# A four-layer graph network on eight cores: new step lists, contiguous weight blocks, extra dummy matmuls

### What does this kernel compute?

```python
def _L0(x, adj, ...):
    weight = adj * exp(query @ key.T)
    return (weight / weight.sum(2)) @ value
def _L1(x, adj, ...):
    x = relu(adj @ (x @ W1) + b1)
    x = relu(adj @ (x @ W2) + b2)
    return adj @ (x @ W3) + b3
def _L2(x, adj, ...):
    h = layer_norm(relu(hypergraph_conv(x, adj, W1, b1))) * gamma + beta
    return hypergraph_conv(h, adj, W2, b2) + x
def _L3(x, adj, ...):
    scores = q @ k.T * SCALE * (2 * adj)      # 8 heads of 32
    return (softmax(scores) @ v) @ Wo.T + bo

x = _layernorm(x + _L0(x, adj, ...))
x = _layernorm(x + _L1(x, adj, ...))
x = _layernorm(x + _L2(x, adj, ...))
x = _layernorm(x + _L3(x, adj, ...))
```

### Which lines change?

All five step lists are new; the steps themselves are the same, but for three more calls of keep_busy. On TensorE the steps of streams 0 and 1 now often stand together, as do those of 2 and 3. The weight array in DRAM was one matrix of 128 rows, of which each load took some columns; now each load's block is stored on its own, one after the other, in one piece. The groups of dummy matmuls hold 6, 3, 3 and 3 matmuls instead of one group of 6. The beginnings of the lists:

```diff
     "PE": [
-        ("keep_busy", 0), ("set_att", 0), ("gram", 0), ("set_vec", 0), ("set_down", 0), ("gram_turn", 0), ("gram", 1),
-        ("att_v", 0), ("set_wo", 0), ("gram_turn", 1), ("att_t", 0), ("att_v", 1), ("att_scores", 0), ("att_t", 1),
-        ("gram", 2), ("gram", 3), ("att_scores", 1), ("gram_turn", 2), ("att_out_high", 0), ("att_out", 0),
+        ("keep_busy", 0), ("keep_busy", 1), ("keep_busy", 2), ("gram", 0), ("set_att", 0), ("set_vec", 0),
+        ("gram", 1), ("keep_busy", 3), ("gram_turn", 0), ("set_down", 0), ("gram_turn", 1), ("att_v", 0),
+        ("att_v", 1), ("set_wo", 0), ("att_t", 0), ("gram", 2), ("att_t", 1), ("gram", 3), ("gram_turn", 2),
+        ("att_scores", 0), ("att_scores", 1), ("att_v", 2), ("att_out_high", 0), ("gram_turn", 3),
...
     "DVE": [
-        ("set_reps", 0), ("incidence", 0), ("set_rep", 0), ("incidence", 1), ("degrees", 0), ("set_vec", 0),
-        ("set_column", 0), ("gram_scale", 0), ("rest_att", 0), ("rest_Wv0T", 0), ("degrees", 1), ("gram_scale", 1),
-        ("set_down", 0), ("set_wo", 0), ("incidence", 2), ("incidence", 3), ("att_exp", 0), ("degrees", 2),
+        ("set_reps", 0), ("incidence", 0), ("incidence", 1), ("degrees", 0), ("set_rep", 0), ("gram_scale", 0),
+        ("incidence", 2), ("set_vec", 0), ("set_column", 0), ("rest_att", 0), ("degrees", 1), ("rest_Wv0T", 0),
+        ("gram_scale", 1), ("set_down", 0), ("set_wo", 0), ("incidence", 3), ("degrees", 2), ("gram_scale", 2),
...
     "POOL": [
-        ("x_rest", 0), ("x_rest", 1), ("x_bias", 0), ("x_rest", 2), ("v0_rest", 0), ("x_bias", 1), ("v0_rest", 1),
-        ("e0_rest", 0), ("adj_rest", 0), ("e0_rest", 1), ("x_rest", 3), ("adj_rest", 1), ("x0_stats", 0),
+        ("x_rest", 0), ("x_rest", 1), ("v0_rest", 0), ("v0_rest", 1), ("x_rest", 2), ("x_rest", 3),
+        ("e0_rest", 0), ("e0_rest", 1), ("x_bias", 0), ("x_bias", 1), ("v0_rest", 2), ("x_bias", 2), ("x0_stats", 0),
...
     "SP": [
-        ("load_bv3", 0), ("load_folded", 0), ("load_adjT", 0), ("load_folded", 1), ("load_adjT", 1), ("load_Wv0T", 0),
-        ("load_WdownT", 0), ("load_xT", 0), ("load_xT", 1), ("load_WoT", 0), ("load_rows", 0), ("load_x", 0),
-        ("load_W3", 0), ("load_xT", 2), ("load_adjT", 2), ("load_adjT", 3), ("load_xT", 3), ("load_x", 1),
-        ("load_W2", 0), ("load_x", 2), ("load_WupT", 0), ("load_x", 3), ("load_Wqk3T", 0), ("load_adj", 0),
+        ("load_bv3", 0), ("load_adjT", 0), ("load_folded", 0), ("load_adjT", 1), ("load_folded", 1),
+        ("load_adjT", 2), ("load_Wv0T", 0), ("load_WdownT", 0), ("load_xT", 0), ("load_xT", 1), ("load_WoT", 0),
+        ("load_rows", 0), ("load_adjT", 3), ("load_xT", 2), ("load_xT", 3), ("load_W2", 0), ("load_WupT", 0),
+        ("load_x", 0), ("load_x", 1), ("load_Wqk3T", 0), ("load_x", 2), ("load_x", 3), ("load_W3", 0),
...
@@ -370,15 +373,18 @@
             at = {n: width(WEIGHTS[:i]) for i, n in enumerate(names + ["end"])}
             ends = {n: at[m] for n, m in zip(names, names[1:] + ["end"])}
 
+            def block_of(begin, end):
+                return A["weights"][P * begin:P * end].rearrange("(p n) -> p n", p=P)
+
             def load(first, last):
-                columns = A["weights"][:, at[first]:ends[last]]
+                columns = block_of(at[first], ends[last])
                 place = biases[:] if first == "bq0" else split[:, at[first] - at["W1"]:ends[last] - at["W1"]]
                 sp.dma_start(place, columns).then_inc(weights_in[last], 16)
 
             def load_folded(o):
                 size = width(FOLDED) // C
                 begin = at["Wqk0"] + o * size
-                sp.dma_start(folded[:, o * size:(o + 1) * size], A["weights"][:, begin:begin + size]).then_inc(folded_in[o], 16)
+                sp.dma_start(folded[:, o * size:(o + 1) * size], block_of(begin, begin + size)).then_inc(folded_in[o], 16)
 
             def load_xT(s):
                 sp.dma_start(xT[s][:], A["xT"][s]).then_inc(xT_in[s], 16)
@@ -445,7 +451,7 @@
 
             def keep_busy(s):
                 pe.wait_ge(fill_ready, 1)
-                for _ in range(6):
+                for _ in range(6 if s == 0 else 3):
                     mm(bank(0, 0), fill[:, 0:P], fill[:])
 
 
@@ -1361,10 +1367,15 @@
     }
     weights = np.concatenate(
         [w[name].reshape(c, P, m).transpose(1, 0, 2).reshape(P, c * m) for name, c, m in WEIGHTS], axis=1)
+    at = {name: width(WEIGHTS[:i]) for i, (name, _, _) in enumerate(WEIGHTS + [("end", 0, 0)])}
+    ends = dict(zip([name for name, _, _ in WEIGHTS], list(at.values())[1:]))
+    half = width(FOLDED) // C
+    spans = [(at[first], ends[last]) for first, last in LOADS] + [(at["Wqk0"] + o * half, at["Wqk0"] + (o + 1) * half) for o in range(C)]
+    blocks = np.concatenate([weights[:, begin:end].reshape(-1) for begin, end in sorted(spans)])
     rows = np.stack([v["L0_gnn_Wv_b"], v["L1_gnn_b3"], v["L2_gnn_b2"], v["L3_gnn_bo"]])
     xT = x.reshape(CORES, n, GB, P, C, P).transpose(0, 1, 5, 4, 2, 3).reshape(CORES, n, P, C, N2)
     split = {"x": grouped(x), "xT": np.ascontiguousarray(xT), "adj": grouped(adj), "adjT": grouped(adj.transpose(0, 2, 1))}
-    shared = {"weights": np.ascontiguousarray(weights), "rows": rows}
+    shared = {"weights": blocks, "rows": rows}
     cores = [{f"in_{k}": a for k, a in {**{k: a[core] for k, a in split.items()}, **shared}.items()} for core in range(CORES)]
 
     nc = bacc.Bacc("TRN2", target_bir_lowering=False, num_devices=CORES)
```

More of the change, by code:

```diff
@@ L72 @@
 ORDER = {
-    "PE": [("keep_busy", 0), ("set_att", 0), ("gram", 0), ("set_vec", 0), ("set_down", 0), ("gram_turn", 0), ("gram", 1),
-        ("att_v", 0), ("set_wo", 0), ("gram_turn", 1), ("att_t", 0), ("att_v", 1), ("att_scores", 0), ("att_t", 1),
-        ("gram", 2), ("gram", 3), ("att_scores", 1), ("gram_turn", 2), ("att_out_high", 0), ("att_out", 0),
-        ("att_v", 2), ("gram_turn", 3), ("att_out_high", 1), ("att_out", 1), ("att_t", 2), ("att_v", 3), ("gcn_ax", 0),
-        ("att_scores", 2), ("att_t", 3), ("gcn_ax", 1), ("gcn_1_high", 0), ("gcn_1", 0), ("att_scores", 3),
[7 rows of a table removed]
[L85 to L94, removed]
[8 rows of a table removed]
@@ L103 @@
-    "DVE": [("set_reps", 0), ("incidence", 0), ("set_rep", 0), ("incidence", 1), ("degrees", 0), ("set_vec", 0),
-        ("set_column", 0), ("gram_scale", 0), ("rest_att", 0), ("rest_Wv0T", 0), ("degrees", 1), ("gram_scale", 1),
-        ("set_down", 0), ("set_wo", 0), ("incidence", 2), ("incidence", 3), ("att_exp", 0), ("degrees", 2),
-        ("gram_scale", 2), ("degrees", 3), ("att_exp", 1), ("gram_scale", 3), ("att_out", 0), ("x0_means", 0),
-        ("x0_stats", 0), ("att_out", 1), ("x0_norm", 0), ("x0_means", 1), ("x0_stats", 1), ("rest_W1", 0),
-        ("gcn_ax", 0), ("x0_norm", 1), ("rest_W2", 0), ("rest_W3", 0), ("att_exp", 2), ("gcn_ax", 1), ("rest_WupT", 0),
[6 rows of a table removed]
-        ("gcn_2a", 3), ("hyper_down", 0), ("hyper_x", 2), ("hyper_y", 0), ("gcn_3s", 3), ("hyper_out", 0),
[21 rows of a table removed]
@@ L137 @@
-    "ACT": [("high_att", 0), ("x_high", 0), ("high_Wv0T", 0), ("gram_turn", 0), ("x_high", 1), ("att_v", 0),
-        ("adj_high", 0), ("gram_turn", 1), ("v0_high", 0), ("x_high", 2), ("adj_high", 1), ("att_t", 0), ("att_v", 1),
-        ("v0_high", 1), ("att_exp", 0), ("att_t", 1), ("x_high", 3), ("e0_high", 0), ("att_exp", 1), ("gram_turn", 2),
-        ("high_W1", 0), ("e0_high", 1), ("high_W2", 0), ("att_v", 2), ("high_W3", 0), ("v0_high", 2), ("gram_turn", 3),
-        ("att_t", 2), ("att_v", 3), ("gcn_ax", 0), ("high_WupT", 0), ("v0_high", 3), ("att_exp", 2), ("att_t", 3),
[8 rows of a table removed]
-        ("y2_high", 1), ("high_WoT", 0), ("mha_q", 0), ("hyper_x", 3), ("mha_k", 0), ("mha_v", 0), ("y2_high", 2),
[8 rows of a table removed]
@@ L159 @@
-    "POOL": [("x_rest", 0), ("x_rest", 1), ("x_bias", 0), ("x_rest", 2), ("v0_rest", 0), ("x_bias", 1), ("v0_rest", 1),
[13 rows of a table removed]
-    "SP": [("load_bv3", 0), ("load_folded", 0), ("load_adjT", 0), ("load_folded", 1), ("load_adjT", 1), ("load_Wv0T", 0),
-        ("load_WdownT", 0), ("load_xT", 0), ("load_xT", 1), ("load_WoT", 0), ("load_rows", 0), ("load_x", 0),
-        ("load_W3", 0), ("load_xT", 2), ("load_adjT", 2), ("load_adjT", 3), ("load_xT", 3), ("load_x", 1),
-        ("load_W2", 0), ("load_x", 2), ("load_WupT", 0), ("load_x", 3), ("load_Wqk3T", 0), ("load_adj", 0),
-        ("load_adj", 1), ("load_adj", 2), ("load_adj", 3), ("store0", 0), ("store1", 0), ("store0", 1), ("store1", 1),
-        ("store0", 2), ("store1", 2), ("store0", 3), ("store1", 3)],
+    "PE": [("keep_busy", 0), ("keep_busy", 1), ("keep_busy", 2), ("gram", 0), ("set_att", 0), ("set_vec", 0),
+        ("gram", 1), ("keep_busy", 3), ("gram_turn", 0), ("set_down", 0), ("gram_turn", 1), ("att_v", 0),
+        ("att_v", 1), ("set_wo", 0), ("att_t", 0), ("gram", 2), ("att_t", 1), ("gram", 3), ("gram_turn", 2),
```

(36 more changed lines are left out.)

### What did one profiled run look like?

How to read it: one execution, slowest core, us unless ns; L and a number is a source line. 1 busy time by engine, 2 the same in 40 slices (tenths; PEclk the granted TensorE clock), 3 DMA queues, 4 the chain that set the end, 5 groups by cost and what they waited for, 6 DMA issues and landing times.

```text
span 165.5 us, 3272 instructions; the slowest of 8 cores (162.5 to 165.5 us)
## 1 busy us (share of the span) xinstructions
PE 145.9 (88%) x1174; PEld 131.8 (80%) x1174; DVE 141.3 (85%) x338; ACT 112.9 (68%) x329; POOL 90.4 (55%) x97
## 2 busy tenths in 40 slices
PE   6679991898989999999989999999899689998980
PEld 4377891797889989999879998889889478876860
DVE  6574999688997799785985998989999997999994
ACT  3013692185887877887539917989899499999730
POOL 2003584368576343047957868739586803965532
PEclk9995999599999999999999999999999999999999
DMA  4898996000000000101000000000000000010022
GB/s 75 219 288 192 314 330 239 0 0 0 2 4 0 0 4 32 32 0 29 11 0 16 20 0 0 0 6 0 0 0 4 0 0 4 32 36 0 4 95 95
DMA packets 5056, 8.62 MB, mean 52 GB/s; under 512 B 688, under 2 KB 2736, under 8 KB 5040
## 3 DMA queue, kind: packets, MB, share of 16 engines
q1 hardware_dynamic: 5040, 8.41, 17.3%
HBM read 7.36 MB, written 1.05 MB: 51 GB/s over the span
## 4 chain that ended last, share of the span: by engine, by line
DVE 43%; PE 32%; ACT 6%; DMA 5%; POOL 5%; issue 5%; SPq 2%; DVEq 0%; ACTq 0%
PE ps L413 26%; DVE x L1114 7%; DMA split<-in_weights 5%; DVE pr L1166 4%; DVE mx L1172 3%; DVE split L1029 3%; DVE st L1105 3%; POOL rstd L1307 2%; PE ps L726 2%; DVE var L1109 2%; DVE pr L1187 1%; DVE sqs L1131 1%; PE ps L757 1%; DVE sqs L1129 1%; DVE z_rest L1120 1%
## 5 line engine op out<-in xcount | busy, mean ns | idle before, releaser
L939 ACT ACTIVATE pr<-pr,mx 128x128 f32<-128x128 f32 x64 | 24.9, 395 | 2.8 <-DVE mx L1172 2.7
L1275 POOL TENSOR_TENSOR x<-x,rows 128x512 f32<-128x512 f32 x16 | 21.7, 1361 | 1.1 <-DMA x<-in_x 1.1
L1320 POOL TENSOR_TENSOR pr<-pr,den 128x512 f32<-128x512 f32 x14 | 14.5, 1044 | 12.1 <-DVE den L1177 11.9
L1114 DVE TENSOR_SCALAR x<-x,st,rstd 128x256 f32<-128x256 f32 x24 | 18.5, 810 | 1.8 <-POOL rstd L1307 1.6
L1307 POOL TENSOR_TENSOR rstd<-var,neg_half 128x2 f32<-128x2 f32 x12 | 9.1, 761 | 19.3 <-DVE var L1109 19.2
L1265 POOL TENSOR_TENSOR xT_rest<-xT,xT_high 128x512 fp32r<-128x512 f32 x4 | 5.1, 1284 | 14.9 <-ACT xT_high L835 14.9
L1120 DVE TENSOR_TENSOR z_rest<-ps,z_high 128x512 fp32r<-128x512 f32 x16 | 10.6, 684 | 2.7 <-ACT z_high L896 2.2
L1302 POOL TENSOR_TENSOR up_rest<-upT,up_high 128x512 fp32r<-128x512 f32 x8 | 11.1, 1391 | 3.0 <-ACT upT L906 3.0
L939 ACT ACTIVATION_READ_ACCUMULATOR pr<-pr,mx 128x1 f32 x64 | 12.3, 192 | 0.0
L1172 DVE TENSOR_REDUCE mx<-pr 128x4 f32<-128x512 f32 x16 | 10.7, 673 | 0.1
L1166 DVE SCALAR_TENSOR_TENSOR pr<-ps,adjB 128x512 f32<-128x512 f32 x16 | 10.5, 674 | 0.0
(11 more groups left out here) (212 smaller groups left out, 554.3 us busy)
## 6 DMA issues: line engine op xcount, KB each, us to landing
split<-in_weights SPq DMA_DIRECT2D x4, 512.0 KB, 11.5
xT<-in_xT SPq DMA_DIRECT2D x4, 256.0 KB, 9.8
x<-in_x SPq DMA_DIRECT2D x4, 256.0 KB, 11.2
out_x<-x SPq DMA_DIRECT2D x8, 128.0 KB, 1.8
split<-in_weights SPq DMA_DIRECT2D x1, 516.0 KB, 8.7
folded<-in_weights SPq DMA_DIRECT2D x2, 257.0 KB, 5.1
adjT<-in_adjT SPq DMA_DIRECT2D x4, 128.0 KB, 8.3
rows<-in_rows SPq DMA_DIRECT2D x1, 512.0 KB, 11.5
```

The lines of the kernel that those rows point to most:

```text
L939: act.activation(pr[s][:, b, k, :], pr[s][:, b, k, :], ACT.Exp, bias=mx[s][:, b, k:k + 1], accum_out=den[s][:, b, 0, k:k + 1]).then_inc(ex ...
L1114: dve.tensor_scalar(t[:, b, :], t[:, b, :], per_graph(i, s)[:, b, 1:2], rstd[i][s][:, b:b + 1], ALU.subtract, ALU.mult).then_inc(x_ready[i ...
L1275: pool.tensor_tensor(t[s][:], t[s][:], row.unsqueeze(1).broadcast_to([P, GB, D]), ALU.add).then_inc(done, 1)
L1320: pool.tensor_tensor(pr[s][:, b, heads], pr[s][:, b, heads], den[s][:, b, 1, heads].unsqueeze(2).broadcast_to([P, HB, P]), ALU.mult).then_ ...
```

### How fast was the old version?

| | |
|---|---|
| time, median of 3 runs (lowest, highest) | 167.25 us (166.99, 167.43) |
| the profiled execution's time | 167.32 us |
| its span, slowest core (fastest core) | 165.5 us (162.5) |
| TensorE busy | 145.9 us, 88% |
| VectorE busy | 141.3 us, 85% |
| ScalarE busy | 112.9 us, 68% |
| GpSimd busy | 90.4 us, 55% |
| chain that ended last | DVE 43%, PE 32%, ACT 6%, DMA 5%, POOL 5% |
| mean granted TensorE clock, by core | 0.975 to 0.990 |

### What was expected?

The prediction took a chain crossing TensorE and VectorE to bound the kernel before 30 us, and both engines to be near nine tenths busy from 40 us. 167.25 - 2.9 + 1.3 - 0.8 gave 164.8 us, range 161.5 to 168.4.

### Did it help?

Change in run time: -7.4%.

| | before | after |
|---|---|---|
| time, median of 4 runs (lowest, highest) | 167.12 us (166.49, 167.43) | 154.67 us (154.46, 154.76) |
| span of the profiled execution, slowest core | 165.5 us | 153.0 us |
| TensorE busy, slowest core | 145.9 us, 88% | 142.0 us, 93% |
| VectorE busy, slowest core | 141.3 us | 126.9 us |
| GpSimd busy, slowest core | 90.4 us | 89.1 us |

The time after is 0.926 of that before (95% interval 0.923 to 0.929), 12.5 us less. The work is the same, and yet VectorE is busy for 14.4 us less.

A forecast was written before the change was run, and what follows sets the result against it.

The forecast's parts named there:

- 2.9 of earlier start: Before 30 us: 1.5 us from the incidence leaving the chain and 1.4 us from a faster set_down.
- 1.3 given back: Before the first rstd: net charge for x_bias following e0_rest on GpSimd, less adjT residues taken out, 1.3 us.
- TensorE waits before 30 us for a chain through VectorE: Before 30 us: TensorE, with 0.86 us of work between 25 and 30 us, waits for VectorE's steps after set_down.
- One incidence of 1.5 us leaves the chain: Before 30 us: stream 2's incidence moves into VectorE's early gaps, taking 1.5 us off the chain.
- The dummy matmuls hold the clock up, 1.4 us: Ahead of set_down: full clock would cut its 3.47 us to about 2.0, another 1.4 us gained.
- The row additions queued ahead of the first rstd on GpSimd return 1.3 us: On GpSimd: x_bias of streams 0 and 1, 1.36 us each, less two adjT residues, costs 1.3 us net.
- The contiguous blocks bring nothing: Weight loads: same bytes, and matrices landing in the same rows, so no gain was given.
- From 40 us on VectorE and TensorE are near nine tenths busy, so the lists can tidy only small waits, 0.8 us: From 40 us on: pairing the streams tidies only small waits between two busy engines, 0.8 us gained.
- The way to a slower end: GpSimd's queue, 4.8 us before x0's first rstd, and coarser pairing give 169.5 us; slower by over 0.3%: 0.21.

### Why the time fell by 12.5 us where 2.4 were predicted

**The main cause.** In the old order many VectorE operations began while GpSimd was in the middle of one, and stood still until it was over. The new lists keep them apart: of the 192 normalisations of the eight cores 96 began beside a large GpSimd operation before (256 elements or more of each partition), and 8 after. The time by which VectorE operations exceeded the shortest of their kind fell from 18.8 to 7.5 us (mean of the cores); the 24 normalisations took 18.5 us on the slowest core before and 9.7 after. That this lay on the path was shown without touching any list: with each large GpSimd operation of the kernel before written as two halves, so that VectorE could get in between, the kernel took 162.0 us in place of 166.9, or 0.965 of its time. The same edit made the kernel after 2.0 us slower by medians, as there was little left to win. With the halves in both kernels the new order is worth 5.3 us, with whole operations 12.5; by this difference about 7 us of the gain are collisions avoided. The halves also cost GpSimd some 9 us of its own time in either kernel, and the ratios of the halved kernels are known to about one per cent each, so 7 us is an estimate from two pairs of runs, not a pure measure.

**The rest**, some 5 us, is the order itself, an earlier start above all. What the pairing of the streams brings by itself was not tested. With only the first steps of the lists new (29 of TensorE's 173, 22 of VectorE's 199, 23 of ScalarE's, 8 of GpSimd's, and all loads), together with the weight blocks and the extra dummy matmuls, the kernel took 165.2 us; with only the later steps new, and the weight blocks, 160.7; with everything, 154.7. So the early steps are worth 1.7 us ahead of the old order and 6 us ahead of the new one. A tenth of the matmuls was done 4 us earlier with either order behind them, but behind the old order the first normalisations ran into row additions again (2.62 us for a pair whose shortest takes 0.74) and TensorE waited for them. The extra dummy matmuls and the contiguous weight blocks together bring about 2 us: with neither the new lists took 156.75 us, with the dummy matmuls alone 156.1. How the 2 us divide is not secured.

The early steps were forecast to bring 1.6 us net (2.9 of earlier start less 1.3 given back), and 1.7 was measured for them ahead of the old order. That is luck: of the terms one did not come, one came about 2.5 us larger, and what took the surplus was not in the sum.

Point by point:

- *TensorE waits before 30 us for a chain through VectorE.* Right. TensorE had 0.86 us of work between 25 and 30 us before and 4.39 after, and the last gram step of the set-up came 5.4 us earlier (29.90 to 24.51 us on the slowest cores).
- *One incidence of 1.5 us leaves the chain.* Right in kind, too small in size: a tenth of the matmuls was done 4.1 us earlier. VectorE's four rescaling steps, read as a fixed 4.78 us, were themselves stretched by GpSimd: three of them took 1.51 us each beside its large operations on that core, and 0.48 us where they stood alone. In the kernel after they take 1.7 us together. The end of the gap also ended a low clock: from 30 to 40 us it was 0.84 of full on the slowest core before (0.91 in the mean of the cores) and 1.00 after, by an estimate from these shares 1.6 us of TensorE's time on that core and 0.9 in the mean.
- *The dummy matmuls hold the clock up, 1.4 us.* Wrong. The granted clock between 12 and 16 us was 0.58 before and 0.65 after on the slowest cores. set_down took 1.9 to 2.0 us where it was quick; it took longer than that on three cores before (2.6 to 3.7 us) and on six after (2.5 to 3.5 us), 2.5 and 2.7 us in the mean. With the lists alone only two cores had the long form. Twelve of the fifteen dummy matmuls were over at 6.8 us and the last three ran just ahead of set_down, at 12.54 us on the slowest core; set_down came at 12.4 to 14.0 us.
- *The row additions queued ahead of the first rstd on GpSimd return 1.3 us.* Wrong as a wait in GpSimd's queue: the first rstd (one over the standard deviation, which GpSimd makes from VectorE's var) began 0.08 us behind its var. What a row addition cost was 0.7 us by holding up that var on VectorE, and it lay beside TensorE's path, whose chain is TensorE's own for 14.82 us from 30.20 us on. The first normalisation began at 36.49 us in place of 38.11 on the slowest cores, so it kept 1.6 of the 5.4 us.
- *The contiguous blocks bring nothing.* Probably wrong: with the blocks undone alone the kernel took 156.1 us against 154.7, though the intervals of the two ratios overlap.
- *From 40 us on VectorE and TensorE are near nine tenths busy, so the lists can tidy only small waits, 0.8 us.* **This is the step that failed.** VectorE's busy share was taken for work. More than a tenth of it was waiting for GpSimd, counted as busy, since an operation held up has begun. The term was put at 0.8 us; with the later steps new and the early ones old the kernel took 6.2 us less. The sign stood in the trace of the kernel before: the normalisation took 810 ns in the mean, and 400 at its shortest.
- *The way to a slower end, more GpSimd work ahead of the normalisation,* looked at GpSimd's place in the chain and not at what its operations do to VectorE's. Its figures do not add up either: 4.8 us against 2.9 and one more make 170.2 us, not 169.5, and the residue among the 4.8 is one of 128x516, which takes 1.3 us and not 0.74.

The Trainium skill, on its page "SBUF — State Buffer" under "Who interferes with whom", says that VectorE and GpSimd share a pair of ports as an exclusive lock, and that an operation of VectorE contends if it runs in a two-port mode, or if it has two SBUF inputs and GpSimd's operation reads SBUF. The traces here agree: sums of two SBUF tiles were held and operations with a PSUM operand and an SBUF one were not. And the normalisation, with one tile in SBUF and two per-partition operands, behaves as one that contends; in which mode it ran no trace shows. All 96 of the kernel before that began beside a large GpSimd operation took between 0.53 and 1.39 us, where 0.40 is the shortest. But 24 began beside a GpSimd operation on two elements of each partition and took 0.40 to 0.42 us, so not every GpSimd operation holds VectorE. In the kernel after 40 began beside such a small one, none longer than 0.42 us, and 8 beside a row addition, all about 1.37.

### What carries over to other kernels?

A busy share is not work: compare the mean of a group with its shortest member, and where they differ by half, look at what the neighbouring engine did at that moment. When VectorE and GpSimd both work in SBUF, the order of the two lists is one schedule. Put GpSimd's large operations beside VectorE operations that have a PSUM operand or are reductions (the residues of a PSUM and an SBUF operand shown below began beside one 24 times of 128 before and 80 times after, and never took over 0.693 us), or, where the order cannot be changed, cut them in halves, which brought 4.9 us to the list with many collisions and cost 2.0 us, by medians, on the one with few. An earlier start is worth what the order behind it can use: the same head of the lists brought 1.7 us or 6.

### What did the runs show of the hardware?

- Which VectorE operations stand still is sharp. This is the residue of a PSUM and an SBUF operand in the kernel before, shortest, median and longest in ns:

```profile
L1120 DVE TENSOR_TENSOR z_rest<-ps,z_high x16: 671/683/693, 42.2 to 87.6; 128x512 fp32r<-128x512 f32 x16
```

Beside it the normalisation, the sum of two SBUF tiles, and an addition on two elements of each partition, all in SBUF:

```profile
L1114 DVE TENSOR_SCALAR x<-x,st,rstd x24: 400/675/1383, 38.1 to 128.3; 128x256 f32<-128x256 f32 x24
```

```profile
L1131 DVE TENSOR_TENSOR sqs<-sqs x4: 425/636/1403, 80.7 to 116.2; 128x256 f32<-128x256 f32 x4
```

```profile
L1109 DVE TENSOR_SCALAR var<-st x12: 156/170/1299, 36.4 to 126.3; 128x2 f32<-128x2 f32 x12
```

  The two-element operation lost up to 1.14 us, so what it costs hangs on GpSimd's operation and not on its own size. The statistics (684 to 722 ns) never lost anything, though they read SBUF and 56 of 96 began beside a large GpSimd operation.
- GpSimd's rstd on 128x2 held nothing, though it took 0.75 us in the mean, as long as a residue of 128x256 (0.74). None of the 88 VectorE operations that began beside one in the kernel after, 40 normalisations among them, was stretched by over 0.1 us.
- It works the other way too. GpSimd's e_rest of 38.88 us in the kernel after took 1.02 us where 0.74 is usual; VectorE was then in the middle of this one:

```profile
38.62 0.68 DVE L1051 TENSOR_TENSOR W_rest<-split,W_high 128x512 fp32r<-128x512 f32 x1
```

- Cutting a GpSimd operation of 128x512 in two cost 0.15 us (twice 756 less 1361 ns).
- Dummy matmuls did not keep set_down at the high clock: between 12 and 16 us the slowest core was granted a mean of 0.65 of it, after TensorE had been busy for all of 4 to 8 us and for 2.72 of the 4 us from 8 to 12.
